# Transformer layer with routed experts on one core: six groups of tiles, early zero matmuls, rows reloaded by group, a new order of the experts' evictions and a narrower last Sinkhorn step

## What was changed

- Groups: 2, 3, 3, 3, 3, 2 tiles instead of 2, 4, 4, 4, 2. All engines' lists are dealt anew, and the PSUM banks with them.
- Start: VectorE clears a tile `warm_by`, and TensorE multiplies zeros by zeros while it waits for the weights, and between the first steps. The 24 rotary-weight matmuls are issued with the four row quarters innermost instead of one quarter's three products in a row, and come first.
- Scores and weighted values: each matmul streams its right operand twice; the second copy is overwritten by the next product.
- Stores and reloads: the rows of `x2` and `h2` are read back per group, in between the stores of later groups, instead of all at the end.
- Sinkhorn: the last row sums are a 16-column matmul, the scaled matrix is transposed on TensorE, instead of a 128-column matmul and a reciprocal of 128 by 128.
- Experts: chunks in another order, a separate PSUM bank for nearly every use, evictions spread over both engines; two chunks are finished by ScalarE and GpSimd instead of one.

```diff
-        N_GROUPS = 5
+        N_GROUPS = 6
...
+            Group(0, 0, 2, 0, h=3, xt=2, q=5, key=0, v=3, s=6,
+                  p=2, pv=(3,), at=4, wo=6, x2=5),
+            Group(1, 2, 3, 1, h=3, xt=0, q=6, key=4, v=3, s=0,
+                  p=5, pv=(3,), at=5, wo=2, x2=3),
...
+            Group(5, 14, 2, 5, h=2, xt=5, q=1, key=6, v=4, s=0,
+                  p=5, pv=(7,), at=1, wo=1, x2=2),
...
             for g in GROUPS:
                 rows = slice(g.first * P, (g.first + g.n) * P)
                 sp.wait_ge(h2_ready, g.k + 1)
                 sp.dma_start(h2_dram[rows, :]...).then_inc(h2_stored, 16)
                 sp.wait_ge(x2_ready, g.pairs_done)
                 sp.dma_start(x2_dram[rows, :]...).then_inc(x2_stored, 16)
-            sp.wait_ge(x2_stored, 16 * N_GROUPS)
-            sp.dma_start(x2s[:, :, :], x2_dram.rearrange("(s t) d -> s t d", t=T)).then_inc(x2s_in, 16)
-            sp.wait_ge(h2_stored, 16 * N_GROUPS)
-            sp.dma_start(h2s[:, :, :], h2_dram.rearrange("(s t) d -> s t d", t=T)).then_inc(h2s_in, 16)
+                if 1 <= g.k < N_GROUPS - 1:
+                    load_x2s(GROUPS[g.k - 1])
+                    load_h2s(GROUPS[g.k - 1])
+            load_x2s(GROUPS[N_GROUPS - 2])
+            load_x2s(GROUPS[N_GROUPS - 1])
+            load_h2s(GROUPS[N_GROUPS - 2])
+            load_h2s(GROUPS[N_GROUPS - 1])
...
-            def rope(n, j):
-                rows, w0 = slice(32 * j, 32 * j + 32), (W_Q, W_K)[n] - W_V
-                product(bank[ROPE_BANK[n][j]][:, :], [w_h[part][rows, w0:w0 + D] for part in range(2)],
-                        [rope_h[rows, part, :, :] for part in range(2)]).then_inc(rope_mm, 1)
+            def rope(n):
+                w0 = (W_Q, W_K)[n] - W_V
+                for of_w, of_rope in ((0, 0), (0, 1), (1, 0)):
+                    for j in range(4):
+                        rows = slice(32 * j, 32 * j + 32)
+                        ins = pe.matmul(bank[ROPE_BANK[n][j]][:, :], w_h[of_w][rows, w0:w0 + D],
+                                        rope_h[rows, of_rope, :, :], start=(of_w == of_rope == 0), stop=(of_w == 1))
...
                 for s in range(g.w):
-                    ins = product(g.s[:, s * T:(s + 1) * T],
+                    ins = product(g.s_twice[:, s * T:(s + 2) * T].rearrange("p (r t) -> p r t", r=2),
                                   [Qx[:, part, s, :, :].rearrange("p g t -> p (g t)") for part in range(2)],
-                                  [KT[part][:, s, :] for part in range(2)])
+                                  [KT[part][:, s, :].unsqueeze(1).to_broadcast([P, 2, T]) for part in range(2)])
...
-                                      [V1[part][:, i, head, :] for part in range(2)])
+                                      [V1[part][:, i, head, :].unsqueeze(1).to_broadcast([P, 2, HD + 1]) for part in range(2)])
...
+            def warm(times, spare=3):
+                for _ in range(times):
+                    pe.matmul(bank[spare][:, 0:P], warm_by[:, :], warm_by[:, :], start=True, stop=True)
+            pe.wait_ge(warm_ready, 1)
+            warm(72)
             pe.wait_ge(w_lo, 1)
             pe.wait_ge(rope_in, 16)
             pe.wait_ge(c_in, 16)
+            rope(0)
+            warm(26)
+            turn(0)
...
             dve.wait_ge(colsum_done, SINKHORN_ITERS)
-            tk.step(dve.scalar_tensor_tensor(Cj[:, :], bank[2][:, 0:T], 1.0, row_of, ALU.mult, ALU.mult,
-                                             accum_out=csum[:, :]))
-            tk.step(dve.reciprocal(cinv[:, :], csum[:, :]))
-            dve.tensor_scalar(scaled[:, :], all_of_row, cinv[:, 0:1], None, ALU.mult).then_inc(scaled_ready, 1)
-            dve.wait_ge(rowsumB_done, 1)
-            tk.step(dve.reciprocal(rinv[:, :], bank[3][:, 0:P]))
-            tk.step(dve.scalar_tensor_tensor(G[:, :], KAT[:, :], cinv[:, 0:1], rinv[:, :], ALU.mult, ALU.mult))
+            dve.reciprocal(Cj[:, :], bank[2][:, 0:T]).then_inc(c_ready, 1)
+            dve.wait_ge(c_ready, SINKHORN_ITERS)
+            dve.scalar_tensor_tensor(own_c[:, :], Cj[:, :], 1.0, row_of, ALU.mult, ALU.mult,
+                                     accum_out=cinv[:, :]).then_inc(cinv_ready, 1)
+            dve.wait_ge(rowsum_done, SINKHORN_ITERS)
+            tk.step(dve.reciprocal(R[:, :], bank[3][:, 0:T]))
+            dve.tensor_tensor(scaled[:, :].rearrange("p (b e) -> p b e", e=E), KA[:, :].rearrange("p (b e) -> p b e", e=E),
+                              R[:, :].unsqueeze(2).to_broadcast([P, T, E]), ALU.mult).then_inc(scaled_ready, 1)
+            dve.wait_ge(scaledT_done, 1)
+            dve.wait_ge(cinv_ready, 1)
+            tk.step(dve.tensor_scalar(G[:, :], bank[4][:, 0:P], cinv[:, 0:1], None, ALU.mult))
...
+            one_hot(1)
             one_hot(0)
...
+            one_hot(2)
+            copy_xg(0, 0)
+            one_hot(3)
+            sum_gates()
+            copy_yT(1)
+            copy_xg(3, 0)
+            copy_xg(2, 0)
+            copy_y(0)
+            low_y(0)
+            low_y(1)
+            copy_y(2)
+            low_y(2)
+            low_y(3)
+            finish(2)
+            finish(3)
```

More of the change, by code:

```diff
@@ L270, in lm_layer @@
         NCH = T // CHUNK
[L271 to L274, removed]
+        GATHER_BANK = ((5, 7, 1, 7), (4, 4, 0, 6))
+        TURN_BANK = (2, 6, 4, 7)
+        EXPERT_BANK = (5, 3, 0, 2)
+        Y_BANK = (5, 7, 0, 6)
+        SCAT_BANK = (1, 4, 2, 3)
+        GATE_BANK = 1
+        TOP_RECIPROCAL = 1
         class Group:
@@ L323, in _, with load_x2s, load_h2s @@
             sp.dma_start(exp_sb[:, :, :], experts).then_inc(exp_in, 16)
+            def load_x2s(g):
+                rows = slice(g.first * P, (g.first + g.n) * P)
+                sp.wait_ge(x2_stored, 16 * (g.k + 1))
+                sp.dma_start(x2s[g.seqs, :, :], x2_dram[rows, :].rearrange("(s t) d -> s t d", t=T)).then_inc(x2s_in, 16)
+            def load_h2s(g):
+                rows = slice(g.first * P, (g.first + g.n) * P)
+                sp.wait_ge(h2_stored, 16 * (g.k + 1))
+                sp.dma_start(h2s[g.seqs, :, :], h2_dram[rows, :].rearrange("(s t) d -> s t d", t=T)).then_inc(h2s_in, 16)
             for g in GROUPS:
@@ L378, in _ @@
             pool.tensor_copy(ident_h[:, :], ident).then_inc(split_done, 1)
[L379 to L382, removed]
+            pool.wait_ge(h2s_in, 16 * N_GROUPS)
+            for c in (0, 1):
+                pool.wait_ge(gated, GATED[c])
+                rows = slice(c * CHUNK, (c + 1) * CHUNK)
+                pool.tensor_tensor(res[:, rows, :], res[:, rows, :], h2s[:, rows, :], ALU.add).then_inc(res_ready[c], 1)
         @block.scalar
@@ L531, in _ @@
-            guess_rstd(ln_h, GROUPS[1])
-            copy_experts()
-            apply_h(GROUPS[1], 0)
+            mask_q(GROUPS[0], 2)
+            take_k(GROUPS[0])
+            copy_h(GROUPS[1])
+            guess_rstd(ln_h, GROUPS[1])
+            exps(GROUPS[0])
+            embed(5)
+            take_p(GROUPS[0])
+            take_v(GROUPS[0])
             copy_xnT(GROUPS[1])
-            exps(GROUPS[0])
-            take_p(GROUPS[0])
+            mask_p(GROUPS[0], 2)
+            take_q(GROUPS[1])
@@ L537, in _ @@
             embed(7)
[L538 to L539 removed]
             take_k(GROUPS[1])
[L541 to L542 removed]
+            copy_h(GROUPS[2])
+            guess_rstd(ln_h, GROUPS[2])
+            take_v(GROUPS[1])
+            apply_h(GROUPS[2], 0)
+            exps(GROUPS[1])
+            copy_xnT(GROUPS[2])
+            take_p(GROUPS[1])
             embed(9)
[L544 removed]
+            mask_p(GROUPS[1], 1)
+            take_q(GROUPS[2])
@@ new lines, in _ @@
+            mask_q(GROUPS[2], 1)
+            take_v(GROUPS[2])
+            guess_rstd(ln_h, GROUPS[3])
+            guess_rstd(ln_h2, GROUPS[0])
+            embed(11)
+            apply_h(GROUPS[3], 0)
+            exps(GROUPS[2])
+            copy_xnT(GROUPS[3])
+            take_p(GROUPS[2])
+            take_attnT(GROUPS[1])
+            embed(12)
+            mask_p(GROUPS[2], 3)
+            take_q(GROUPS[3])
+            mask_p(GROUPS[2], 1)
+            copy_x2T(GROUPS[0])
+            take_k(GROUPS[3])
@@ L600, in _ @@
+            take_k(GROUPS[5])
+            guess_rstd(ln_h2, GROUPS[3])
+            mask_q(GROUPS[5], 1)
             copy_x2T(GROUPS[2])
-            guess_rstd(ln_h2, GROUPS[3])
+            apply_h2(GROUPS[3], 0)
+            take_v(GROUPS[5])
+            exps(GROUPS[5])
+            take_p(GROUPS[5])
             take_attnT(GROUPS[4])
-            apply_h2(GROUPS[3], 0)
+            mask_p(GROUPS[5], 1)
             guess_rstd(ln_h2, GROUPS[4])
             copy_x2T(GROUPS[3])
+            take_attnT(GROUPS[5])
@@ L640, in _, with copy_xg @@
-            act.wait_ge(scat_done, ON_ACT + 1)
-            act.wait_ge(gate_ready, 1)
-            for b in range(CHUNK):
-                row = ON_ACT * CHUNK + b
```

(261 more changed lines are left out.)

549 lines of the change are left out of this document (230 added, 319 removed).

## The computation

```python
h = concat([emb_n[hash_n(x)] for n in (2, 3, 4)]) @ proj_w.T + proj_b   # three gathers per position

q, k, v = LN(h) @ Wq.T, LN(h) @ Wk.T, LN(h) @ Wv.T                      # + biases, q scaled
q, k = rotate(q, t), rotate(k, t)                                       # t: one of 16, the "time" axis
h = h + softmax(q @ k.T) @ v @ Wo.T + bo                                # 8 heads of 16, over the 16 times

x2 = LN(h)
logits = x2 @ gate_weight                                               # 8 experts
gates = sinkhorn(clip(logits, 1e-6), 8 iterations)                      # columns, then rows, normalised
vals, idx = top_k(gates.T, 128 // 8)                                    # 16 tokens for each expert
h = h + scatter(idx, experts[e] @ x2[idx] * vals)
```

## The kernel as it stood

| | before |
|---|---|
| time, median of 3 runs | 152.19 us (152.09 to 152.78) |
| profiled execution: time, span | 151.14 us, 149.2 us |
| mean granted clock of TensorE | 0.961 |
| TensorE busy (matmul) | 118.6 us, 79% |
| VectorE busy | 105.4 us, 71% |
| ScalarE busy | 81.2 us, 54% |
| GpSimd busy | 52.7 us, 35% |
| chain that ended last | TensorE 41%, VectorE 23%, ScalarE 19%, issue 9%, DMA 4% |

### One profiled run, no edit

The page is one execution under the profiler, slowest core; times in us unless marked ns, Lnnn a source line. Parts: engine busy times, 40 slices in busy tenths (PEclk is TensorE's granted clock), DMA queues, the critical chain, the costliest instruction groups (busy, mean ns, idle before and its releaser), DMA issues.

```text
span 149.2 us, 5018 instructions
## 1 busy us (share of the span) xinstructions
PE 118.6 (79%) x2093; PEld 100.6 (67%) x2093; DVE 105.4 (71%) x350; ACT 81.2 (54%) x160; POOL 52.7 (35%) x58
## 2 busy tenths in 40 slices
PE   0015898898898999989999997798869998769930
PEld 0001552797787889889999986797658776569820
DVE  0761217528957999988699899979954576985880
ACT  3104208618769389977599789666421400039730
POOL 4577777877777877775000000000000000000030
PEclk9999999999999999997799999559999999999998
DMA  3851111211112112213002000404225900000027
GB/s 80 301 182 53 35 53 53 59 53 55 46 46 57 55 57 75 53 40 86 2 7 75 4 0 5 144 0 126 68 60 165 422 15 0 4 0 0 4 70 211
DMA packets 9318, 10.53 MB, mean 71 GB/s; under 512 B 1424, under 2 KB 7824, under 8 KB 9040
## 3 DMA queue, kind: packets, MB, share of 16 engines
q1 hardware_dynamic: 7760, 7.11, 15.0%
q0 software_dynamic: 1536, 3.10, 7.3%
HBM read 7.11 MB, written 3.15 MB: 69 GB/s over the span
## 4 chain that ended last, share of the span: by engine, by line
PE 41%; DVE 23%; ACT 19%; issue 9%; DMA 4%; DVEq 0%; SPq 0%; ACTq 0%
ACT Qx L441 6%; PE bank L688 6%; PE bank L653 5%; ACT Px L470 4%; PE bank L696 4%; PE bank L655 4%; PE bank L654 4%; DMA x_scratch<-x 3%; PE bank L677 2%; PE bank L942 2%; PE bank L955 2%; ACT embT L390 2%; PE bank L715 2%; PE bank L701 2%; DMA edge_sb<-edge 1%
## 5 line engine op out<-in xcount | busy, mean ns | idle before, releaser
L350 POOL DMA_INDIRECT emb<-emb,idx_all x48 | 48.8, 1016 | 17.6 <-issue 14.0
L382 POOL TENSOR_TENSOR res<-res,h2s 128x512 f32<-128x512 f32 x1 | 1.3, 1259 | 73.8 <-ACT res L644 73.8
L696 PE MATMUL bank<-w_hi 128*128 128x128 f16 x223 | 17.4, 219 | 0.9 <-DVE rinv L1449 0.5
L688 PE MATMUL bank<-w_sb,embT 128*128 128x128 f32 x96 | 16.5, 315 | 1.1 <-ACT embT L390 0.6
L688 PEld LDWEIGHTS bank<-w_sb,embT 128*128 128x128 f32 x96 | 14.5, 223 | 2.7 <-ACT embT L390 1.0
L696 PEld LDWEIGHTS bank<-w_hi 128*128 128x128 f16 x223 | 13.9, 100 | 2.0 <-DVE rinv L1449 0.7
L441 ACT ACTIVATE Qx<-QT,c_sb 128x512 f16<-128x512 f16 (+1 forms) x16 | 13.9, 929 | 0.5 <-DVE QT L1193 0.5
L390 ACT ACTIVATE embT<-bank 128x384 f32<-128x384 f32 x13 | 6.4, 490 | 13.4 <-PE bank L677 13.4
L470 ACT ACTIVATE Px<-PT,of_slot 128x1024 f16<-128x1024 f16 (+1 forms) x14 | 12.8, 966 | 0.0
L653 PE MATMUL bank<-KT_hi,Qx 128*128 128x16 f16 x128 | 10.2, 170 | 1.7 <-ACT Qx L441 1.7
L653 PE MATMUL bank<-V_hi,Px 128*128 128x17 f16 x128 | 10.3, 171 | 1.5 <-DVE Px L1235 1.5
(11 more groups left out here) (194 smaller groups left out, 350.8 us busy)
## 6 DMA issues: line engine op xcount, KB each, us to landing
x2s<-x_scratch SPq DMA_DIRECT2D x1, 1024.0 KB, 4.8
h2s<-h_scratch SPq DMA_DIRECT2D x1, 1024.0 KB, 8.0
out<-res SPq DMA_DIRECT2D x4, 256.0 KB, 2.6
emb<-emb,idx_all POOLq DMA_INDIRECT x48, 2.5
h_scratch<-h SPq DMA_DIRECT2D x3, 256.0 KB, 2.3
x_scratch<-x SPq DMA_DIRECT2D x3, 256.0 KB, 2.8
exp_sb<-experts SPq DMA_DIRECT2D x1, 512.0 KB, 5.8
w_sb<-weights SPq DMA_DIRECT2D x1, 454.0 KB, 3.6
```

What stands on the lines that cost most here:

```text
L350: pool.indirect_dma_start(emb[:, j % 8, n, :], None, tables[n], bass.IndirectOffsetOnAxis(ap=idx_all[:, j, n:n + 1], axis=0), bounds_check ...
L688: ins = pe.matmul(g.h[:, i * D:(i + 1) * D], embT[:, j % TPS, n * D:(n + 1) * D], w_sb[:, W_PROJ + n * D:W_PROJ + (n + 1) * D], start=Fals ...
L696: pe.matmul(bank[spare][:, 0:P], w_h[0][:, 0:P], w_h[0][:, 0:P], start=True, stop=True)
```

## Expected

TensorE was taken to bound the kernel up to 111 us, then a chain of small steps. Terms 4 + 2 + 2 + 0.8 + 1 - 3.5 = 6.3 us off 152.2 gave 146.0 us, between 140.5 and 151.5 us.

## Measured

The edit saved 5.4% of the run time.

| | before | after |
|---|---|---|
| time, median of 4 runs | 152.26 us (152.09 to 152.78) | 145.19 us (143.12 to 146.58) |
| ratio to before, 95% interval | | 0.9455 (0.9344 to 0.9566) |
| profiled execution: time, span | 151.14 us, 149.2 us | 143.12 us, 141.3 us |
| last residual of the groups starts (VectorE) | 106.7 us | 100.8 us |
| gates clipped, Sinkhorn starts | 113.5 us | 107.3 us |

Ratios and their intervals leave out slow executions, over 1.5% above the fastest of their kernel (here 145.4 and 146.58 us), while medians and ranges take in all.

What follows compares the result with a forecast made beforehand.

Steps and rivals of the forecast that it cites:

- "I count 4 us" for zeros ahead and interleaved quarters at the start: Start: zeros ahead and interleaved row quarters bring the rotary part to half its time or less; 4 us of 5 counted.
- 24 times, about 10 us: Start: rotary-weight matmuls of 512 columns at 0.43 us each, on TensorE's lower level, were read as about 10 us.
- 2 us for the clock: Groups: matmuls with twice the columns keep TensorE busier where the granted clock fell to 0.79 and 0.58; 2 us saved.
- the two bad stretches: Groups: two stretches of 8 us with granted clock 0.79 and 0.58, a loss of at most 1.7 and 3.4 us.
- 2 us of the 3.78 us wait for the store of x2: Before the last group's second norm: wait stays, but more steps stand between the two writes of x2; 2 us saved.
- 0.8 us in Sinkhorn: Sinkhorn: the 0.97 us reciprocal gives way to a 16-column reciprocal, product, transpose and scaling; about 0.8 us saved.
- 1 us in the experts: Last finishing steps, ending at 145.0 us: VectorE has about 12 us of work after the slots are known; 1 us earlier.
- 3.5 us against it for the sixth group: Groups: some 35 more VectorE steps, 20 more ScalarE steps and 96 weight loads cost about 3.5 us.
- The strongest way to the other side: VectorE and ScalarE pace the groups, sixth group costs 5 us, clock still falls: about 154 us; slower by over 0.5%: 0.15.
- The prediction's first sentence: Up to 111 us TensorE binds, VectorE and ScalarE close behind; from there one chain of small steps sets the end.

## Looking back

### Why the prediction was right in its time and wrong in its start

The prediction gave 146.0 us against 152.2 (its own sum, 6.3 us off, is 145.9), and 145.2 us was measured. That it came so near is luck: it counted 4 us for a start that cost time, and nothing for the largest gain.

The main cause of the gain is that the new lists, with groups of 2, 3, 3, 3, 3 and 2 tiles, put VectorE (and TensorE) to useful work about 8 us earlier: VectorE was busy 22.4 us instead of 14.3 us between 10 and 40 us, and group 0's scores were evicted from 30.1 us instead of 40.3 us on. With these scores held back by 8 us, and nothing else altered, the kernel without its multiplications of zeros went from 141.55 to 149.6 us: in the new lists the lead is carried to the end one for one. Held so, VectorE had done as much by 40 us as in the kernel before (19.9 us of work against 19.8), and the remaining 3.0 us below the kernel before (152.6 us) are the rest of the change, with the clock in it: where each score and weighted value was computed only once, without the doubled columns, the kernel without zeros took 144.65 us, 3.1 us more. Against these gains the zeros cost 3.65 us: without them the changed kernel took 141.55 us instead of 145.2.

VectorE's idle time tells the same. By 40 us it had been idle 20.2 us before and 11.8 us after, later on 23.6 and 18.4 us. So 8.5 of the 13.7 us of idle time taken out lie in the first 40 us; less 5.8 us of added work, this is the 7.9 us of span.

Step by step:

- *"I count 4 us" for zeros ahead and interleaved quarters at the start.* This step failed. The matmuls did become much quicker (0.07 us for 0.43 us), as forecast, but the time was not theirs to give. The zeros taken out made the kernel 3.65 us faster; with the inner order of the quarters undone as well it stayed within 0.3 us of that; the 24 matmuls issued together in the kernel before gave a ratio of 1.0006 (0.9951 to 1.0061). The "24 times, about 10 us" were misread too: three quarters with 9 matmuls and two with 6 already stood together in the old list, the 9 over in 1.42 us (22.07 to 23.49 us), so that all 24 took some 7 us. What is left to bring the scores forward is the new lists, for which the sum had no term: without zeros, and with the quarters' inner order undone, group 0's scores still came at 30.8 us.
- *2 us for the clock.* Right in mechanism and somewhat small: the granted clock in the two bad stretches went from 0.79 and 0.58 to 1.00, and the wider matmuls are worth 3.1 us without the zeros. With the zeros in place, taking the width back gave a ratio of 0.9563 against 0.9546, which shows no difference.
- *2 us of the 3.78 us wait for the store of x2.* Mis-sized: from the last residual to Sinkhorn only 0.3 us were won. A piece of 3.78 us on the chain is not 3.78 us of idle time: VectorE did other work meanwhile and waited 1.2 us before and 0.9 us after. Without the zeros that wait was gone and the stretch took 5.6 us instead of 6.8, so 1.2 us of the 2 were there to be had.
- *0.8 us in Sinkhorn, 1 us in the experts.* 0.5 and 1.2 us by the milestones.
- *3.5 us against it for the sixth group.* Never tried alone. VectorE's busy time did grow, by 5.8 us over the whole kernel, and its total idle time fell from 43.8 us (149.2 less 105.4) to 30.1 us (141.3 less 111.2), so that idle time took the added work up. Whether it was free is not shown: group 0's scores came 10.2 us sooner, but the last group's residual only 5.9 us.
- *The strongest way to the other side, an earlier start used up in waiting.* In the new lists the lead was not used up. The kernel before looks more like it: quicker rotary matmuls brought nothing there, and earlier scores made it 4.8 us slower, though the granted clock was lower in that run, 0.83 against 0.93 from 40 to 112 us.

The prediction's first sentence, that TensorE binds the kernel up to 111 us, is neither shown nor refuted: the clock's 3.1 us speak for TensorE near the path, VectorE's idle time for VectorE.

The chain of waits of the changed kernel goes through the gathers up to 71 us, and that reads as if nothing before could matter. Holding the scores, which leaves the gathers alone (the last one starts at 67.2 us, and at 67.9 us without the hold), cost 8.05 us. A chain shows one path that ended last, not how little shorter the others are.

Open: what share of the early fill comes from three tiles per group and what from the order within the lists. Neither was tried alone, since the banks and lists hang on both. That a fetch of code on top of the store is what makes the zeros dear is likely, not shown.

### What to carry to other kernels

Before counting the time that a quicker step frees, hold the step behind it by a known time, or put the quick step alone into the old kernel: the first shows whether a lead reaches the end, the second whether the step was in the way. In a kernel whose engines follow fixed lists, compare how much each engine has done by a given time; a difference there that no later idle time can take up is worth its full length. Test warming matmuls by taking them out, and widen matmuls that are needed anyway before adding instructions.

### What the runs showed of the hardware

- Matmuls of 32 rows in different row quarters overlapped in whichever order the products came, as long as the quarters stood together: 12 of 512 columns in 0.8 us with zeros ahead and in 1.5 us without, in either order. In the kernel before, a quarter by itself took 0.43 us for each of its three, while three quarters in a row took 1.42 us for nine.
- Doubling columns from 16 to 32 and from 17 to 34 kept the granted clock at 1.00 from 80 to 110 us in the kernel without zeros, where it read 0.63 to 0.83 with single columns; the matmuls start 0.025 us apart either way. In one run with doubled columns it still read 0.85 from 80 to 90 us.
- Zeros at the start did not raise the granted clock later: from 10 to 40 us it read 0.94 with them and 0.94 without. Up to 20 us it read 1.00 in both, although the 12 projection matmuls at 15 us took 1.50 us with the zeros and 2.50 us without; so the granted clock does not show this difference.
- The same zeros cost 0.95 us as 44 matmuls of 512 columns and 3.65 us as 162 of 128 columns.
